# GNN and mixture-of-experts kernel: the fill of `a_f` starts after VectorE's shift of the sources, and the table of positions is made at level 2 in a buffer of its own

## The edit

GpSimd waits on a new semaphore ahead of its fill of `a_f`; VectorE raises it when it has shifted the sources right. `iota_pos` moves from the expert part's shared memory to a buffer of its own, and its iota from behind the last level to between the weight splits of levels 2 and 3. VectorE waits for it ahead of `hot_place`, and for one constant fewer ahead of `pick`.

```diff
+        iota_pos = sb("iota_pos", [P, P, 2 * NT], bf16)
...
-        iota_pos = sb("iota_pos", [P, P, 2 * NT], bf16, ffn)
...
+        edge_hi_done = sem("edge_hi_done")
+        pos_ready = sem("pos_ready")
...
+            pool.wait_ge(edge_hi_done, 1)
             pool.memset(a_f[:], 0.0).then_inc(a_zeroed, 1)
             chain(pool.memset(tri_bf[:], 0.0))
...
             split_weights(1)
-            for l in range(2, LEVELS + 1):
-                split_weights(l)
+            split_weights(2)
+            pool.iota(iota_pos[:], pattern=[[1, P], [0, 2 * NT]], base=0, channel_multiplier=0,
+                      allow_small_or_imprecise_dtypes=True).then_inc(pos_ready, 1)
+            split_weights(3)
...
-            pool.iota(iota_pos[:], pattern=[[1, P], [0, 2 * NT]], base=0, channel_multiplier=0, **small)\
-                .then_inc(ffn_consts, 1)
...
             dve.tensor_single_scalar(lo_nat[:], src_nat[:], P - 1, ALU.bitwise_and).then_inc(edge_lo_done, 1)
-            chain(dve.tensor_single_scalar(hi_nat[:], src_nat[:], 7, ALU.arith_shift_right))
+            dve.tensor_single_scalar(hi_nat[:], src_nat[:], 7, ALU.arith_shift_right).then_inc(edge_hi_done, 1)
+            dve.wait_ge(edge_hi_done, 1)
             dve.scalar_tensor_tensor(edge_nat[:, 1, :, :], hi_nat[:], float(KEY), dst_nat[:], ALU.mult, ALU.add)\
...
-            dve.wait_ge(ffn_consts, 11)
+            dve.wait_ge(ffn_consts, 10)
...
+            dve.wait_ge(pos_ready, 1)
             dve.tensor_tensor(hot_place[:], iota_pos[:],
```

## The program it belongs to

```python
def _edge_conv(x, src, dst, W, b):
    m = concat([x[dst], x[src] - x[dst]]) @ W + b
    s = segment_sum(m, dst); cnt = segment_sum(ones, dst)
    return s / maximum(cnt, 1)
# gnn: h = relu(_edge_conv(h, ...)) three times; cat([x, h1, h2, h3]) @ Wf + bf
x = x + gnn(layernorm(x), src, dst)
# ffn: gate = x @ Wg + bg; top 2 of 8 experts; y_e = gelu(x @ W1[e] + b1[e]) @ W2[e] + b2[e]
x = x + ffn(layernorm(x))
```

## Where the time went without the edit

| what | value |
|---|---|
| time, median of 3 runs | 183.71 us |
| the profiled execution's span | 180.7 us |
| busy: PE, DVE, ACT, POOL | 145.0, 94.3, 65.5, 74.4 us |
| chain of waits that ended last | PE 63%, DVE 16%, DMA 9%, issue 4% |
| GpSimd idle ahead of the level-3 weight split (L588, at 76.40 us) | 4.28 us |
| VectorE L1206, PSUM and SBUF to SBUF, start 101.39 us | 0.20 us |

### One profiled run, no edit

One profiled execution on the slowest core, in us unless ns is written; L12 is line 12 of the kernel. 1 busy time (PEld: TensorE's weight loads), 2 busy tenths in 40 slices (PEclk: granted clock), 3 DMA queues, 4 the chain that ended last, 5 costly groups with the idle time before them and its releaser, 6 DMA issues.

```text
span 180.7 us, 3032 instructions
## 1 busy us (share of the span) xinstructions
PE 145.0 (80%) x971; PEld 121.7 (67%) x972; DVE 94.3 (52%) x235; ACT 65.5 (36%) x183; POOL 74.4 (41%) x99
## 2 busy tenths in 40 slices
PE   0462375999999999989999648998999999999700
PEld 0341263998898999989999638765777666666600
DVE  6799999868799640413039887432223222223100
ACT  8224787467312231223122181223433433334200
POOL 8503950000498059030000910047465556663661
PEclk9999999999999999999999956999999999999995
DMA  4639999950000789200000413014244343332332
GB/s 143 192 48 384 365 366 370 363 166 4 5 4 0 222 252 371 96 5 0 0 4 0 151 55 138 4 29 82 39 67 76 60 77 70 58 61 30 58 58 29
DMA packets 16055, 20.33 MB, mean 113 GB/s; under 512 B 1754, under 2 KB 12388, under 8 KB 15908
## 3 DMA queue, kind: packets, MB, share of 16 engines
q1 hardware_dynamic: 13492, 16.54, 27.9%
q0 software_dynamic: 2544, 3.54, 12.1%
HBM read 16.81 MB, written 3.26 MB: 111 GB/s over the span
## 4 chain that ended last, share of the span: by engine, by line
PE 63%; DVE 16%; DMA 9%; issue 4%; ACT 2%; POOL 2%; POOLq 1%; ACTq 0%; DVEq 0%
PE cnt_ps L1653 9%; PE bank L1634 6%; PE bank L1504 6%; DMA out_rows<-y_sb,row_put 4%; PE cnt_ps L1504 4%; PE g_ps L1634 4%; DVE hot_lo L967 3%; PE g_ps L1340 3%; PE g_ps L1339 3%; PE g_ps L1341 3%; PE cnt_ps L1647 3%; DMA out_rows<-y_sb,row_of 2%; PE bank L1627 2%; PE cnt_ps L1339 2%; DVE hot_key L970 2%
## 5 line engine op out<-in xcount | busy, mean ns | idle before, releaser
L1653 PE MATMUL cnt_ps<-w_sb,h_t 128*128 x104 | 24.7, 380 | 1.1 <-ACT h_t L883 1.1
L1653 PEld LDWEIGHTS cnt_ps<-w_sb,h_t 128*128 128x128 f32 x104 | 18.8, 190 | 3.8 <-issue 1.8
L649 POOL DMA_INDIRECT out_rows<-y_sb,row_of x10 | 15.9, 1591 | 12.5 <-DMA out_rows<-y_sb,row_of 9.9
L643 POOL DMA_INDIRECT xg<-x_rows,row_of x12 | 12.0, 1004 | 18.3 <-DVE row_of L1308 15.0
L1395 PE MATMUL bank<-hot_key,hot_lo 125*128 125x45 bf16 (+4 forms) x80 | 8.3, 243 | 10.9 <-DVE hot_key L970 6.8
L967 DVE TENSOR_TENSOR hot_lo<-iota_lo,edge_rel 125x1024 bf16<-125x1024 int16 x20 | 14.0, 698 | 1.5 <-PE g_ps L1395 1.5
L1278 DVE TENSOR_TENSOR y_sb<-cnt_ps,b_bc 128x256 f32<-128x256 f32 x13 | 5.5, 425 | 17.6 <-PE cnt_ps L1653 17.6
L1395 PEld LDWEIGHTS bank<-hot_key,hot_lo 125*128 125x128 bf16 x80 | 5.3, 123 | 13.2 <-DVE hot_key L970 12.3
L1634 PE MATMUL bank<-w_sb,xt 128*128 x28 | 13.4, 600 | 0.7 <-ACT xt L887 0.5
L1274 DVE TENSOR_TENSOR h_pre<-bank,b_bc 128x512 f32<-128x512 f32 x7 | 4.8, 692 | 15.0 <-PE bank L1634 15.0
L879 ACT ACTIVATE h_act<-h_pre 128x512 f32<-128x512 f32 x13 | 8.2, 630 | 9.3 <-DVE h_pre L1274 9.3
(11 more groups left out here) (299 smaller groups left out, 421.7 us busy)
## 6 DMA issues: line engine op xcount, KB each, us to landing
w_sb<-in_L_ffn_W SPq DMA_DIRECT2D x16, 512.0 KB, 10.2
b_bc<-in_L_ffn_b SPq DMA_DIRECT2D x8, 256.0 KB, 5.1
w_stage<-in_L_gnn_W SPq DMA_DIRECT2D x3, 512.0 KB, 5.8
w_stage<-in_L_gnn_Wf SPq DMA_DIRECT2D x4, 256.0 KB, 7.3
b_bc<-in_L_ffn_b SPq DMA_DIRECT2D x1, 1024.0 KB, 8.2
x_rows<-x_f SPq DMA_DIRECT2D x1, 640.0 KB, 3.2
x_sb<-in_x SPq DMA_DIRECT2D x1, 512.0 KB
out_rows<-x_sb SPq DMA_DIRECT2D x1, 512.0 KB
```

Source lines behind the costliest of these rows:

```text
L643: pool.indirect_dma_start(out=xg[:, b, :], out_offset=None, in_=x2_rows, in_offset=bass.IndirectOffsetOnAxis(ap=rows, axis=0)).then_inc(x_ ...
L649: pool.indirect_dma_start(out=out, out_offset=bass.IndirectOffsetOnAxis(ap=rows, axis=0), in_=y_sb[:, b, :], in_offset=None, compute_op=AL ...
L1653: last = pe.matmul(bank[3][:, 0:D], h_t[:, k, :], w2_sb[:, ds(e, 1), k, :], start=k == 0, stop=k == HC - 1)
```

## Measured

New time over old: 0.9704, so faster.

The kernel after takes 177.17 us (median of 4 runs, 176.8 to 178.8), the kernel before in the same comparison 183.25 us. The ratio is 0.9704, 95% interval 0.9656 to 0.9753: 3.0% faster. The profiled execution's span fell from 180.7 to 175.3 us. Executions over 1.5% longer than the fastest of their kernel are left out of the ratios. Three of the four executions of the kernel after took 176.8 to 177.2 us with a granted clock of 0.978 to 0.990 on average over the span; the fourth took 178.8 us with 0.960.

What follows compares the result with a forecast made beforehand. The prediction took VectorE, held up by long GpSimd instructions, to bound the kernel in both places. Its terms were 183.7 - 1.5 - 2.5 - 1.3 + 0.1 = 178.5 us, with 8 chances in 10 between 176.9 and 180.5.

Steps and rivals of the forecast that it cites:

- That VectorE is held up by GpSimd, and by the form of its instruction: Opening and routing: long GpSimd instructions hold VectorE's scales until they end; PSUM-reading instructions run undisturbed, one in 0.20 us.
- The opening: Start of the kernel: first one-hot waits for the moved fill, starts near 7 us instead of 8.63; 1.5 us gained.
- The routing's hold: Expert routing: rstd scale shrinks from 2.88 to about 0.2 us, the chain to the gather moves up 2.5 us.
- The clock: TensorE's gap in the routing shrinks to about 1.4 us, clock stays full, first gather takes 2.4 us: 1.3 us gained.
- The moved iota at level 2: Level 2: the 4.16 us iota fits a 4.28 us GpSimd gap while VectorE reads PSUM; 0.1 us charged.

## Review

### Why the prediction was right

The main cause of the gain of 3.0% (183.25 to 177.17 us) is that two long GpSimd instructions, the 2.9 us fill of `a_f` and the 4.2 us iota of positions, no longer run where VectorE issues a scale or a bit operation of one tensor with a constant, so that VectorE isn't held until they end. VectorE's scale of `span_diag` fell from 2.86 to 0.26 us and its 128x5 scale of rstd from 2.88 to 0.16 us, both on the chain that sets the end. In the two traces the gain is 5.4 us: 1.28 in the opening, 2.59 between the rstd scale and the prefix sums, 1.24 in the first gather, and under 0.3 in the rest.

**That VectorE is held up by GpSimd, and by the form of its instruction: right.** With the iota left in the routing and the rstd scale alone rewritten as an add of the tensor to itself, the add took 0.15 us under the iota, where the scale had taken 2.88. The page "SBUF — State Buffer" of the Trainium skill, section "Who interferes with whom", says that VectorE and GpSimd share a pair of ports that one instruction holds for its whole length, that scales and copies of one tensor can take it, and that an instruction with two inputs in SBUF collides only with a GpSimd instruction that reads SBUF. The add under an iota, which reads nothing, agrees with it, and so does the one-hot, an instruction with two inputs, that took 0.69 us with and without the fill beside it.

**The opening, forecast 1.5 us, measured 1.28: the size was near by luck, the reason given for it failed.** I expected the first one-hot to wait for the moved fill until about 7 us, which would leave 1.5 us of the 2.7 removed. It didn't wait: it started at 6.42 us, 2.21 us earlier than before, with the fill still running until 6.71. What takes most of the difference back is the load of x, which the forecast left out. It is issued at 2.10 us and is waited for until 11.50 us, where 1.38 us of the lead are left. With the weight loads of level 0, and all that is issued behind them, held back until x had landed, the wait of 0.52 us was gone, and the statistics of x started at 10.86 us. With the fill moved alone, VectorE waited 0.67 us for x and the routing came 1.31 us earlier. The overlooked load was one that ended while VectorE was still busy in the kernel before, so that no row of waits named it. A smaller part, about 0.3 us, went in the one-hots and small instructions between. One key one-hot took 0.47 us instead of 0.34: it had started 0.02 us behind a GpSimd instruction that reads SBUF. With the fill moved alone it started 0.11 us ahead of the same GpSimd instruction and took 0.34 us, and GpSimd's took 0.39 instead of 0.29.

**The routing's hold, forecast 2.5 us, measured 2.59: right.** With the iota moved alone, the stretch from the rstd scale to the prefix sums took 2.20 us instead of 4.78. One tie was missed that changed nothing here: VectorE's `pick` also waited by semaphore for the iota, as the last of 11 constants. When only the hold was taken away, `pick` stood 1.33 us until the iota's end. Moving the iota removes both.

**The clock, forecast 1.3 us, measured 1.24: the size was right, the reason why the clock stays up only in part.** The prediction took from the kernel before that the clock falls about 2 us into a gap of TensorE, and so outlasts one of 1.4 us. Before, TensorE stood idle for 4.03 us ahead of the prefix sums, the granted clock fell to half (1.2 GHz), and the first gather took 3.72 us; in the profiled execution of the kernel after the gap is 1.37 us, the clock stays at 1.00, and the gather takes 2.47 us. With the 22 small matmuls that shorten this gap left out of the kernel after, the gap was 2.62 us, the granted clock in it 0.58 on average, and the gather 3.60 us. So the length of the gap matters, but here the clock fell about 0.4 us into it and not 2. Nor does the short gap make sure of the clock: in the profiled execution of the kernel after with x's load alone in the queue it stayed full through the same 1.37 us, fell in the 1.00 us gap right ahead of the gather, and the gather took 3.96 us. Of the four executions of the kernel after one had a mean granted clock of 0.960 and took 178.8 us, beside 176.8 to 177.2 for the others; with the iota moved alone it was two of four. That the profiled execution kept its clock was in part luck, and what decides it from one execution to the next isn't shown. The other way round, 80 small matmuls in the kernel before, with the hold in place, gave a gain of 1.2 to 2.8 us in four of six executions; the one trace is of one of the other two and shows a gather of 4.03 us, so this size rests on times alone.

**The moved iota at level 2, charged 0.1 us: no cost seen.** VectorE's products beside it kept their 0.56 us, and from the first product of level 0 to the rstd scale the kernel after took 69.01 us, the kernel before 68.94. From the sums of level 0 to the rstd scale the four traces with the moved iota took 53.1 to 53.7 us and the four with the iota in its old place 53.2 to 53.7.

**The sum.** The terms gave 5.2 us and the traces show 5.4. The median fell by 6.1 us, from 183.25 to 177.17, where 178.5 was forecast from 183.7. The profiled execution of the kernel before was its fastest (about 182.6 us), that of the kernel after lay at its median (177.12), and most of the 0.7 us between the two gains is this. The forecast of 178.5 was 1.3 us too high: 0.45 of it is the starting value, the rest is this and the 0.2 us between the sums.

### What to carry to other kernels

A tiny VectorE instruction that takes microseconds and ends together with a GpSimd instruction beside it is likely held by it: move the long fill or iota to a stretch where VectorE reads PSUM or idles, or give the VectorE instruction two tensor inputs if GpSimd only writes there (0.15 us instead of 2.88 under the iota). Then look for what waits next: a load that ended under the old delay (here x's) shows up in no row of the kernel before. A gap of TensorE that gets shorter can be worth a second gain, here 1.24 us beside 2.59, when the clock then stays up; compare several executions before you count on it.

### What the runs showed of the hardware

- A scale of 5 elements in each of 128 partitions was held for 2.7 us, as one of 80x80 elements was for 2.6; being tiny doesn't spare it, its form does (0.15 us as an add under the same iota).
- When a key one-hot, with two inputs in SBUF, and a small GpSimd instruction that reads SBUF met, the one that had started second took longer: 0.47 us instead of 0.34 for VectorE, or 0.39 instead of 0.29 for GpSimd.
- TensorE's clock fell in gaps of 2.62 us (about 0.4 us into it), 2.73 and 4.03 us (about 2 us into each; 2.7 us into the one of 4.03 us with the fill moved alone), and stayed full through gaps of 1.37 us. In two executions it fell later all the same, about the start of the gather behind a 1.00 us gap: once after the long gap had been filled with 80 small matmuls, once in the kernel after with x's load alone.
- Holding back the 768 KB of weights that were issued behind x's load, and the small loads behind them, made x land 0.64 us earlier, at 10.83 us.
